# Column sums of the rounded context from GpSimd pair sums, with a split first weight slice and a shorter row-scale chain

## The chip, the cores and the metric

The kernel runs on one NeuronCore of a Trainium2 chip. The metric is the device time of one execution in microseconds (us). Five engines take part, each working through its own program in order and waiting on semaphores: TensorE (PE; its weight loads are listed as PEld), VectorE (DVE), ScalarE (ACT), GpSimd (POOL) and SyncE (SP), which issues most of the DMAs.

## The reference

Two blocks over `x` (2 x 256 rows of 512) and a context `ctx` (2 x 512 rows of 512):

```python
x = x + L0_xattn(layernorm(x), ctx)   # q1 = fake_quant(x1), q2 = fake_quant(ctx); q1 @ q2
x = x + L0_ffn(layernorm(x))          # x @ W.T + top-2-of-8 LoRA experts, rank 16
x = x + L1_xattn(layernorm(x), ctx)   # softmax((x Wq.T + bq)(ctx Wk.T + bk).T * scale) @ ctx
x = x + L1_ffn(layernorm(x))          # x @ W.T + bias + sum of 16 scaled rank-16 updates
```

Here `fake_quant(v) = (clip(round(v / s + z), 0, 255) - z) * s`, and `layernorm` has no weights. With whole numbers a and c (rounded value minus 128) the first product is s1 s2 (a - n1)(c - n2), so it needs a @ c, the column sums of c over the 512 context rows, and the row sums of a.

## The kernel before, in words

The 512 rows of x are four tiles of 128 (two per batch element); a context batch element is four tiles of 128 rows. Everything is resident; each engine's program is written out by hand as a list of steps, and semaphores count results. The order of that list is the schedule: an engine that waits holds back everything behind it.

Stages, in the order in which TensorE passes them:

1. **Warm-up and M.** 32 small matmuls on constants (L952), then M = Wq.T Wk for the third stage, 16 products of 128x512 in f32 (`m_slice`, L959, two instructions each). M fills TensorE while the first layer's data arrive; it is cut into pieces placed between the steps of the first layer.
2. **First layer.** DVE takes the row statistics of x (`l0_row_statistics`, `moments`), POOL makes the inverse root and from it scale and offset (`affine`: L316, then L334, L335, L336), ACT scales and rounds x to int32 (`rows_scaled`, L437), DVE clips it and subtracts 128 into bf16 (`l0_round`, L683). The context goes the same way in four halves (`ctx_scaled`, L445; `ctx_round`, L688, into `cq`). PE transposes a row pair (`turn_quantised(b)`, L984), ACT copies the result out of PSUM (`aqT_evac(b)`, L455), PE multiplies (`quantised(t)`, L1002, four matmuls a tile) and adds up rows (`sums(t)`, L1009; they wait for both copies, `aqT_ready >= 2`). The column sums are a matmul of a ones matrix with each of the four context tiles (`column_sums(b)`, L992, four matmuls of 128x512 in bf16, all of one batch element into one bank). DVE then forms `base(t)` = x plus the column-sum term (L706), `row_sums` (L701) and `x1(t)` (L712).
3. **Second layer norm and ffn.** For each tile: statistics on DVE, inverse root and offset on POOL (`norm_rows`, L316 and L324), y on ACT (`normalised`, L475), transposes on PE (`turn`, L1026), copy on ACT (`yT_evac`, L481) and remainder on DVE (`rows_low`, L720). The products use a high and a low part of each operand: three matmuls for one (`three`, L943 to L945). `first_layer(t)` (L1041, L1044) makes router and LoRA inputs, `main(t, ks)` the main product. `turn(LN2, 0)` waits for `row_sums`, `turn(LN2, 1)` for all four `base`, since they write the banks that these read; `first_layer(0)` and `first_layer(1)` wait for `x1(2)` and `x1(3)` for the same reason.
4. **Router, experts, folding of the 16 updates into one weight, attention, last layer,** in the same style. POOL makes the low parts of all operands (`low`, L341).

SP issues the transfers in one list (`weights`, `rows`, `context`, L252 to L292): Wq slice 0, the vector of constants, slices 1, x, context, and so on; ACT issues Wk slice 0 (L432).

```python
def column_sums(b):
    if b == 1:
        pe.wait_ge(S["base_ready"], TPB)
    for c in range(CT):
        pe.wait_ge(S["cq_ready"], 2 * b + c // 2 + 1)
        ins = mm(bank[SB_BANK][:], ones_b[:], cq[:, b, c, :], start=c == 0, stop=c == CT - 1)
    ins.then_inc(S["sb_done"], 1)
```

Of the kernel before, what the change touches and what calls it, by code (L numbers as in the profile page):

```python
# [31 lines left out]
BF16 = mybir.dt.bfloat16  # L32
# [57 lines left out]
def two_blocks(nc, x_d, ctx_d, ctxT_d, wq_d, wk_d, wT_d, la_d, lb_d, w1T_d, a_d, b_d, bias_d, vecs_d, out_d):  # L90
    es = ExitStack()
    with es:
# [51 lines left out]
        p_l = [sb(f"p_l{i}", [P, CT, P], F32R, place["cq"] + (2 + i) * CT * P * 4) for i in range(2)]  # L144
        cu = [sb(f"cu{b}", [P, CT, D], I32) for b in range(BATCH)]
# [34 lines left out]
        aff = sb("aff", [P, 2, NT])  # L180
# [19 lines left out]
        sm = sb("sm", [P, 5, NT])  # L200
        assert free[0] <= nc.sbuf_usable_end, free[0]
# [3 lines left out]
        def V(name, rows=slice(0, P)):  # L205
            return vecs[rows, VECS[name]]

        names = """d_vecs d_la d_wT d_lb d_w1T d_a d_b d_bias d_out
            id_ready rstd_ready vq_ready vu_ready cq_ready la_lo wT_lo eb_ready ctx_lo cT_lo weff_lo shift_prod resb_ready
            x_u ctx_u m_hi u_sb aqT_ready la_hi wT_hi ctx_hi cT_hi yT_hi tmp_sb hr_ready gex_ready  # L210
            ea_hi eb_hi lb_hi ea_lo eb_lo lb_lo tmpT_hi tmpT_lo fold_sb weff_hi q_hi shift_sum probs p_hi
            consts nmr_ready var_ready aff_ready aq_ready m_lo c_ready sa_read base_ready x1_ready y_ready yT_lo
# [17 lines left out]
        WARM, WARM_BANK = 32, 7  # L230
# [22 lines left out]
        def _(sp):  # L253
            def weights(k):
                sp.dma_start(wq[:, k, :], wq_d[:, k, :]).then_inc(d_wq[k], 16)
                if k > 0:
                    sp.dma_start(wk[:, k, :], wk_d[:, k, :]).then_inc(d_wk[k], 16)
# [37 lines left out]
        def _(pool):  # L295
# [31 lines left out]
            def affine(b):  # L327

                tiles = slice(b * TPB, (b + 1) * TPB)
                inverse_root(LN1 + b * TPB, TPB)  # L330
                if b == 0:
                    pool.wait_ge(S["consts"], 1)
                pool.wait_ge(S["rstd_ready"], roots[0])
                own.then(nc.gpsimd.tensor_scalar(aff[:, 0, tiles], rstd[:, tiles], con[:, 0:1], None, ALU.mult))  # L334
                own.then(nc.gpsimd.tensor_tensor(nmean[:, tiles], mv[:, tiles, 0], aff[:, 0, tiles], ALU.mult))  # L335
                nc.gpsimd.tensor_scalar(aff[:, 1, tiles], nmean[:, tiles], -1.0, V("zero")[:, 0:1], ALU.mult, ALU.add)\  # L336
                    .then_inc(S["aff_ready"], 1)
# [39 lines left out]
            affine(0)  # L377
            affine(1)
            low("la_hi", 1, "la_lo", la_l, la, la_h)
            norm_rows(LN2 + 0, TPB)  # L380
            wT_low(0)
# [19 lines left out]
            for i in range(3):  # L401
                cT_low(i)
# [3 lines left out]
            cT_low(4)  # L406
            pool.wait_ge(S["c_done"], 1)
            pool.wait_ge(S["u_sb"], 1)
            shift_products(0)
            weff_sum(0)  # L410
            norm_rows(LN3 + TPB, TPB)
            shift_products(1)
            cT_low(5)
            shift_products(2)
            weff_sum(1)
            shift_products(3)
            cT_low(6)
            cT_low(7)
            weff_sum(2)
            weff_sum(3)  # L420
            for i in range(2, BATCH * CT):
                ctx_low(i)
            for m in range(KT):
                weff_low(m)
            pool.wait_ge(S["d_bias"], 16)
            for t in range(NT):
                norm_rows(LN4 + t, 1)
                biased(t)

        @block.scalar  # L430
        def _(act):
            act.dma_start(wk[:, 0, :], wk_d[:, 0, :]).then_inc(d_wk[0], 16)  # L432

            def rows_scaled(t):

                act.wait_ge(S["aff_ready"], t // TPB + 1)
                nc.scalar.activation(qi[t][:], x[:, t, :], ACT.Relu, bias=aff[:, 1, t:t + 1], scale=aff[:, 0, t:t + 1])\  # L437
                    .then_inc(S["x_u"], 1)
# [136 lines left out]

# [5 lines left out]
            for i in range(KT, BATCH * KT):  # L581
                cT_high(i)
            fold_evac(1)
            normalised(LN3, 0)
            normalised(LN3, 1)
            fold_evac(2)
            act.wait_ge(S["u_done"], 1)
            nc.scalar.copy(u_bc[:], bank[U_BANK][:]).then_inc(S["u_sb"], 1)
            yT_evac(LN3, 0)
            yT_evac(LN3, 1)  # L590
# [9 lines left out]
            shift(2)  # L600
            shift(3)
            q_evac(1)
            for i in range(2, BATCH * CT):
                ctx_high(i)
            softmax(0)
            weff_high(0)
            weff_high(1)
# [5 lines left out]
            p_evac(1)  # L613
            softmax(3)
            p_evac(2)
# [3 lines left out]
            for t in range(1, NT):  # L619
                normalised(LN4, t)  # L620
                yT_evac(LN4, t)

        @block.vector
        def _(dve):
# [4 lines left out]
            def constants():  # L629
# [7 lines left out]
                own.then(ts(con[:, 5:7], con[:, 2:4], con[:, 4:5], -1.0, ALU.mult, ALU.mult))  # L637
                ts(con[:, 7:8], con[:, 5:6], con[:, 3:4], -float(D), ALU.mult, ALU.mult).then_inc(S["consts"], 1)
# [3 lines left out]
            def bias_rows(to, w, d_w, bias, sem, k):  # L642

                dve.wait_ge(d_w[k], 16)
                if k == 0:
# [29 lines left out]


# [53 lines left out]
            moments((LN1 + 0, LN1 + 1))  # L730
            ctx_round(0)
            dve.wait_ge(S["aff_ready"], 1)
# [6 lines left out]
            moments((LN1 + 2, LN1 + 3))  # L739
            query_bias_rows(2)  # L740
            ctx_round(2)
            base(0)
            ctx_round(3)
            base(1)
            l0_round(2)
            l0_round(3)
# [5 lines left out]
            base(2)  # L752
            base(3)
            row_sums()
# [5 lines left out]
            res_statistics(LN2, 3, "x1_ready")  # L760
            moments((LN2 + 2, LN2 + 3))
            m_low(0)
            m_low(1)
            m_low(2)
            m_low(3)


            iota_at, gb1_at = (bank[H_BANK][:, NT * HID + at:NT * HID + at + n] for at, n in ((0, EXPERTS), (EXPERTS, HID)))
# [3 lines left out]

# [8 lines left out]

# [5 lines left out]

# [6 lines left out]

# [5 lines left out]
            router_in(2)  # L800
            router_normalised(0)
            router_in(3)
# [11 lines left out]
            for t in range(NT):  # L814
                ts(gd[:, t:t + 1], gmax[:, t, 1:2], gmax[:, t, 0:1], None, ALU.subtract).then_inc(S["gd_ready"], 1)
# [3 lines left out]

            dve.wait_ge(S["gex_ready"], 2)  # L820
            inverse = own.mark(nc.vector.reciprocal(rden[:], gden[:]))

# [18 lines left out]

# [4 lines left out]

# [4 lines left out]

# [5 lines left out]

# [6 lines left out]

# [6 lines left out]

# [6 lines left out]

# [5 lines left out]

# [51 lines left out]
        def _(pe):  # L936
# [17 lines left out]
            def m_slice(k, ms=range(KT)):  # L954

                pe.wait_ge(d_wq[k], 16)
                pe.wait_ge(d_wk[k], 16)
                for m in ms:
                    ins = mm(bank[m][:], wq[:, k, m * P:(m + 1) * P], wk[:, k, :], start=k == 0, stop=k == KT - 1)  # L959
                    if k == KT - 1:  # L960
                        ins.then_inc(S["m_done"], 1)
# [196 lines left out]
            for t in range(NT):  # L1158
                sums(t)
            quantised(2)  # L1160
            quantised(3)
            turn(LN2, 0)
            turn(LN2, 1)
            first_layer(0)
            main(0, range(0, 2))
            first_layer(1)
# [13 lines left out]

# [4 lines left out]

# [11 lines left out]
            for t in range(NT):  # L1197
                lora(t)
            fold(1, range(4, 6))
            fold(2)  # L1200
            turn(LN3, 0)
            fold(3, range(3))
            key_bias()
# [87 lines left out]
```

## Time and profile before

| what | us |
|---|---|
| median of 3 runs (111.88 to 112.85) | 112.3 |
| the profiled execution, its own time | 111.9 |
| span of its trace, first to last instruction | 110.1 |
| TensorE busy in that span | 104.8 |

The profile is of one execution; it took 1.8 us more than its span, and lies 0.4 us below the median. In timeline rows the columns are start, duration, engine, line, operation, output <- input, number of instructions merged into the row, and in brackets the engine's idle time before it with what ended it. Ends of matmuls are modelled and overlap the next one, so the spacing of starts says more than a single duration. In a group row, "10.2, 1290" is busy us in total and mean ns of one.

### The profile page before, as it was taken

What the parts mean: (1) busy time and instruction counts of PE and PEld (TensorE: products, weight loads), DVE (VectorE), ACT (ScalarE), POOL (GpSimd) and SP (SyncE); (2) the same over time, 40 slices, a digit from 0 to 9 for tenths busy, and PEclk for the clock granted to TensorE, in tenths of its full rate; (3) what the DMA queues carried; (4) which work ended last, traced back from release to release, by engine and by line L of the source; (5) the groups of instructions that cost most, each with busy time, mean ns of one, the idle gap of its engine ahead of it and who ended that gap; (6) DMA issues with size and microseconds to landing.
All of it is one profiled execution on the core that took longest, in us unless ns stands there. A gap on an engine that the chain in (4) does not pass through costs nothing.

```text
span 110.1 us, 1679 instructions
## 1 busy us (share of the span) xinstructions
PE 104.8 (95%) x573; PEld 80.8 (73%) x575; DVE 69.0 (63%) x194; ACT 60.5 (55%) x111; POOL 70.3 (64%) x85
## 2 busy tenths in 40 slices
PE   5999999997999998989999999999999999999990
PEld 5844444453788985768779999988887888888890
DVE  0286489799798787878946073553055864784441
ACT  0003996674998944548594794597473344243200
POOL 4002305258799969995689999999999257266000
DMA  2999999999930030000000000000000000001152
GB/s 71 276 341 324 409 406 415 409 418 414 420 152 0 0 95 1 9 0 0 0 0 0 3 6 0 0 0 0 0 0 6 0 3 0 0 0 55 40 191 95
DMA packets 4568, 12.55 MB, mean 114 GB/s; under 512 B 592, under 2 KB 1360, under 8 KB 4048
## 3 DMA queue, kind: packets, MB, share of 16 engines
q1 hardware_dynamic: 4416, 12.19, 29.4%
q10 hardware_dynamic: 144, 0.26, 0.7%
q8 instruction: 4, 0.07, 0.3%
q14 instruction: 4, 0.03, 0.1%
HBM read 11.40 MB, written 1.05 MB: 113 GB/s over the span
## 4 chain that ended last, share of the span: by engine, by line
PE 65%; ACT 10%; DVE 8%; DMA 6%; POOL 4%; issue 2%; SPq 2%; DVEq 0%; ACTq 0%
PE bank L943 12%; PE bank L945 12%; PE bank L944 12%; DMA ctx<-in_ctx 6%; PE bank L1076 5%; PE bank L1026 4%; PE bank L1105 3%; PE bank L1102 3%; PE bank L1101 3%; POOL rstd L316 3%; ACT qi L437 3%; DVE st L665 2%; ACT cu L445 2%; PE bank L1124 2%; ACT y L475 1%
## 5 line engine op out<-in xcount | busy, mean ns | idle before, releaser
L316 POOL TENSOR_TENSOR rstd<-ve,mhalf 128x2 f32<-128x2 f32 (+1 forms) x13 | 9.2, 711 | 24.7 <-DVE ve L674 23.6
L959 PE MATMUL bank<-wk,wq 128*128 128x512 f32 x32 | 15.6, 632 | 0.0
L720 DVE TENSOR_TENSOR yT_l<-bank,yT_h 128x512 fp32r<-128x512 f32 x12 | 8.0, 689 | 11.0 <-ACT yT_h L481 10.9
L475 ACT ACTIVATE y<-res,nmr,rstd 128x512 f32<-128x512 f32 x12 | 9.5, 813 | 7.6 <-POOL nmr L324 7.6
L959 PEld LDWEIGHTS bank<-wk,wq 128*128 128x128 f32 x32 | 6.3, 205 | 6.7 <-issue 6.3
L481 ACT CAST yT_h<-bank 128x512 fp32r<-128x512 f32 x12 | 6.7, 588 | 7.6 <-PE bank L1026 7.4
L341 POOL TENSOR_TENSOR cT_l<-cT,cT_h 128x512 fp32r<-128x512 f32 x8 | 10.2, 1290 | 0.0
L341 POOL TENSOR_TENSOR ctx_l<-ctx,ctx_h 128x512 fp32r<-128x512 f32 x8 | 10.1, 1287 | 0.0
L665 DVE BATCH_NORM_STATS2 st<-res 128x6 f32<-128x512 f32 x12 | 8.1, 688 | 0.2
L1101 PE MATMUL bank<-yT_h,m_h 128*128 128x256 f32 x32 | 8.1, 285 | 0.0
L1102 PE MATMUL bank<-yT_h,m_l 128*128 128x256 f32 x32 | 8.0, 282 | 0.0
L1026 PEld LDWEIGHTS bank<-ident,y 128*128 128x128 f32 x48 | 5.6, 140 | 2.9 <-ACT y L475 2.1
L1026 PE MATMUL bank<-ident,y 128*128 128x128 f32 x48 | 7.0, 276 | 0.6 <-ACT y L475 0.5
L943 PE MATMUL bank<-weff_h,yT_h 128*128 128x512 f32 (+1 forms) x20 | 7.2, 361 | 0.0
L945 PE MATMUL bank<-weff_h,yT_l 128*128 128x512 f32 (+1 forms) x20 | 7.0, 349 | 0.0
L944 PE MATMUL bank<-weff_l,yT_h 128*128 128x512 f32 (+1 forms) x20 | 7.0, 348 | 0.0
L445 ACT ACT_TABLE_LOAD x1 | 1.3, 1283 | 10.0 <-DMA ctx<-in_ctx 10.0
L943 PE MATMUL bank<-wT_h,yT_h 128*128 128x512 f32 x16 | 6.7, 421 | 0.0
L943 PE MATMUL bank<-ctx_h,p_h 128*128 128x512 f32 x16 | 6.6, 414 | 0.0
L943 PE MATMUL bank<-cT_h,q_h 128*128 128x512 f32 x16 | 6.3, 397 | 0.0
L945 PE MATMUL bank<-ctx_h,p_l 128*128 128x512 f32 x16 | 6.3, 394 | 0.0
L945 PE MATMUL bank<-wT_h,yT_l 128*128 128x512 f32 x16 | 6.3, 392 | 0.0
(162 smaller groups left out, 293.5 us busy)
## 6 DMA issues: line engine op xcount, KB each, us to landing
ctx<-in_ctx SPq DMA_DIRECT2D x4, 512.0 KB, 8.9
cT<-in_ctxT SPq DMA_DIRECT2D x2, 1024.0 KB, 11.5
wq<-in_wq SPq DMA_DIRECT2D x4, 256.0 KB, 5.9
x<-in_x SPq DMA_DIRECT2D x2, 512.0 KB, 7.4
wT<-in_wT SPq DMA_DIRECT2D x1, 1024.0 KB, 12.7
w1T<-in_w1T SPq DMA_DIRECT2D x1, 1024.0 KB, 13.6
wk<-in_wk SPq DMA_DIRECT2D x3, 256.0 KB, 7.6
out<-res SPq DMA_DIRECT2D x3, 256.0 KB, 2.0
```

The costliest lines, as they stand in the source:

```text
L316: nc.gpsimd.tensor_tensor(rstd[:, i:i + n], ve[:, i:i + n], mhalf[:, 0:n], ALU.pow)\
L341: nc.gpsimd.tensor_tensor(lo, raw, hi.bitcast(F32), ALU.subtract).then_inc(S[lo_sem], 1)
L475: nc.scalar.activation(y[t][:], res[:, t, :], ACT.Identity, bias=nmr[:, i:i + 1], scale=rstd[:, i:i + 1])\
L665: made[i] = own.mark(nc.vector.bn_stats(st[:, i, :], row))
L720: tt(yT_l[:, :, t, :], bank[TILE_BANK[t]][:].rearrange("p (k t) -> p k t", k=KT), yT_h[:, :, t, :].bitcast(F32), ALU.subtract).then_inc(S[ ...
L943: mm(out, sh, mh, start=first and i == 0, stop=False)
L944: mm(out, sh, ml, start=False, stop=False)
L945: ins = mm(out, sl, mh, start=False, stop=last and i == n - 1)
L959: ins = mm(bank[m][:], wq[:, k, m * P:(m + 1) * P], wk[:, k, :], start=k == 0, stop=k == KT - 1)
L1026: ins = nc.tensor.transpose(to[:, k * P:(k + 1) * P], y[t][:, k * P:(k + 1) * P], ident[:])
L1101: mm(to, m_h[:, k, cols], high[:, k, :], start=k == 0, stop=False)
L1102: mm(to, m_l[:, k, cols], high[:, k, :], start=False, stop=False)
```

## The change

- `column_sums(b)` multiplies the ones matrix with two tiles `cs` instead of four tiles `cq`. `cs` is the sum of a pair of `cq` tiles in bf16, made by POOL (`pair_sum(i)`, four of them, each after its `ctx_round(i)`), placed behind `affine(0)` and `affine(1)`.
- `affine` is one inverse root and one `tensor_scalar` per tile; DVE provides the negated mean and folds the quantiser's scale into the variance (`l0_moments`), and ACT takes `rstd` as scale. `aff_ready` counts tiles.
- Wq slice 0 comes in two pieces: 128 columns first, from SP; the other 384 from ACT behind Wk slice 0. `m_slice(0)` starts on the first piece. The warm-up has 24 matmuls instead of 32.
- ACT runs an activation on a constant at the start, which loads its table then.
- The step lists of all engines are reordered.

```diff
-        WARM, WARM_BANK = 32, 7
+        WARM, WARM_BANK = 24, 7
...
+                if k == 0:
+                    sp.dma_start(wq[:, 0, 0:P], wq_d[:, 0, 0:P]).then_inc(S["d_wq_first"], 16)
+                else:
+                    sp.dma_start(wq[:, k, :], wq_d[:, k, :]).then_inc(d_wq[k], 16)
...
+                pool.wait_ge(S["nmean_ready"], b + 1)
+                for t in range(b * TPB, (b + 1) * TPB):
+                    nc.gpsimd.tensor_scalar(aff[:, t:t + 1], nmean[:, t:t + 1], rstd[:, t:t + 1], V("zero")[:, 0:1],
+                                            ALU.mult, ALU.add).then_inc(S["aff_ready"], 1)
+
+            def pair_sum(i):
+
+                b, h = divmod(i, CT // 2)
+                pool.wait_ge(S["cq_ready"], i + 1)
+                nc.gpsimd.tensor_tensor(cs[:, b, h, :], cq[:, b, 2 * h, :], cq[:, b, 2 * h + 1, :], ALU.add)\
+                    .then_inc(S["cs_ready"], 1)
...
+            wT_low(0)
             norm_rows(LN2 + 0, TPB)
-            wT_low(0)
...
+            act.dma_start(wq[:, 0, P:D], wq_d[:, 0, P:D]).then_inc(d_wq[0], 16)
+
+            act.wait_ge(S["id_ready"], 1)
+            nc.scalar.activation(spare[:], ones[:, 0:1], ACT.Relu)
...
+                ts(ve[:, tiles], mv[:, tiles, 1], EPS, con[:, 8:9], ALU.add, ALU.mult).then_inc(S["var_ready"], TPB)
+                ts(nmean[:, tiles], mv[:, tiles, 0], -1.0, None, ALU.mult).then_inc(S["nmean_ready"], 1)
...
-                for c in range(CT):
-                    pe.wait_ge(S["cq_ready"], 2 * b + c // 2 + 1)
-                    ins = mm(bank[SB_BANK][:], ones_b[:], cq[:, b, c, :], start=c == 0, stop=c == CT - 1)
+                for c in range(CT // 2):
+                    pe.wait_ge(S["cs_ready"], CT // 2 * b + c + 1)
+                    ins = mm(bank[SB_BANK][:], ones_b[:], cs[:, b, c, :], start=c == 0, stop=c == CT // 2 - 1)
...
-            column_sums(1)
-            turn_quantised(1)
-            m_slice(3, range(2, 4))
...
+            m_slice(3, range(2, 4))
+            turn_quantised(1)
+            sums(0)
+            sums(1)
+            quantised(2)
+            sums(2)
+            sums(3)
+            quantised(3)
             column_sums(1)
             turn(LN2, 0)
```

TensorE before, from the column sums of batch element 0 to the first transposes of the second layer norm (`ones_b` with `cq`: column sums; `ident_b` with `qb`: turn_quantised; `wk,wq`: M; `aqT` with ones: sums; `cq,aqT`: quantised):

```order
L992 MATMUL bank<-cq,ones_b 128x512 x4
L1002 MATMUL bank<-cq,aqT_117 128x512 x8
L959 MATMUL bank<-wk,wq 128x512 x2
L992 MATMUL bank<-cq,ones_b 128x512 x4
L984 MATMUL bank<-ident_b,qb 128x128 x8
L959 MATMUL bank<-wk,wq 128x512 x2
L1009 MATMUL bank<-ones_b,aqT_117 128x1 x8
L1009 MATMUL bank<-ones_b,aqT_118 128x1 x8
L1002 MATMUL bank<-cq,aqT_118 128x512 x8
L1026 MATMUL bank<-ident,y_95 128x128 x4
```

The same place of TensorE in the change:

```order
L1029 MATMUL bank<-cs,ones_b 128x512 x2
L1039 MATMUL bank<-cq,aqT_118 128x512 x8
L996 MATMUL bank<-wk,wq 128x512 x4
L1021 MATMUL bank<-ident_b,qb 128x128 x8
L1046 MATMUL bank<-ones_b,aqT_118 128x1 x8
L1039 MATMUL bank<-cq,aqT_119 128x512 x4
L1046 MATMUL bank<-ones_b,aqT_119 128x1 x8
L1039 MATMUL bank<-cq,aqT_119 128x512 x4
L1029 MATMUL bank<-cs,ones_b 128x512 x2
L1063 MATMUL bank<-ident,y_96 128x128 x4
```

The column sums of batch element 1 moved from ahead of the second turn_quantised to behind the last product, and the last two pieces of M moved from behind that turn to ahead of it.

VectorE in the change, from the last two roundings of x and ctx to the remainders of the second layer norm (`qb`, `cq`: roundings; `res<-bank,con,res`: x1; `res<-bank,con,x`: base; `sa`: row_sums; `yT_l`: rows_low):

```order
L732 TENSOR_SCALAR qb<-qi_106 128x512
L737 TENSOR_SCALAR cq<-cu_87 128x1024
L732 TENSOR_SCALAR qb<-qi_107 128x512
L761 SCALAR_TENSOR_TENSOR res<-bank,con,res 128x512 x2
L704 BN_STATS st<-res 128x6 x2
L710 BN_AGGR mv<-st 128x2 x2
L713 TENSOR_SCALAR ve<-mv 128x1 x2
L755 SCALAR_TENSOR_TENSOR res<-bank,con,x 128x512
L750 TENSOR_SCALAR sa<-bank,con 128x4
L755 SCALAR_TENSOR_TENSOR res<-bank,con,x 128x512
L761 SCALAR_TENSOR_TENSOR res<-bank,con,res 128x512 x2
L769 TENSOR_TENSOR yT_l<-bank,yT_h 128x4x128 x2
```

Before, the last rounding of ctx stood three rows higher, between base(0) and base(1), and `sa` behind both last bases; base(2), base(3), x1(2), x1(3) and the two remainders follow one another in both.

GpSimd in the change, from the first inverse root to the offsets of the second layer norm (`cs`: pair_sum):

```order
L320 TENSOR_TENSOR rstd<-ve,mhalf 128x2
L337 TENSOR_SCALAR aff<-nmean,rstd,vecs 128x1 x2
L344 TENSOR_TENSOR cs<-cq 128x512 x2
L320 TENSOR_TENSOR rstd<-ve,mhalf 128x2
L337 TENSOR_SCALAR aff<-nmean,rstd,vecs 128x1 x2
L344 TENSOR_TENSOR cs<-cq 128x512 x2
L349 TENSOR_TENSOR la_hl<-la_f,la_hl 128x4x160
L349 TENSOR_TENSOR wT_l<-wT,wT_h 128x512
L320 TENSOR_TENSOR rstd<-ve,mhalf 128x2
L328 TENSOR_SCALAR nmr<-mv,rstd 128x1 x2
```

Four pair sums and one `wT_l` now stand ahead of the inverse root of the second layer norm; the two short steps between root and `aff` are gone.

## Rows read from the trace of the kernel before

**Rows 1.** Busy time by stage (the windows), two late stretches; PE first
```profile
32.00:58.00 26.00, 25.30 (x134) 20.19 (x134) 20.55 (x76) 17.61 (x37) 22.09 (x25) 1.00 0.04 11
58.00:104.00 46.00, 46.00 (x269) 40.12 (x268) 24.50 (x59) 24.78 (x51) 35.56 (x36) 1.00 0.02 7
```

**Rows 2.** Timeline of TensorE, 21 to 27 us
```profile
21.02 1.03 PE L992 MATMUL bank<-cq,ones_b 128*128 128x512 bf16 x4
21.88 0.67 PE L984 MATMUL bank<-ident_b,qb 128*128 128x128 bf16 x8
22.39 1.94 PE L959 MATMUL bank<-wk,wq 128*128 128x512 f32 x4
24.25 0.55 PE L1009 MATMUL bank<-ones_b,aqT 128*128 128x1 bf16 x16
24.67 1.89 PE L1002 MATMUL bank<-cq,aqT 128*128 128x512 bf16 x7
27.07 1.36 PE L1026 MATMUL bank<-ident,y 128*128 128x128 f32 x8 [0.51 <-ACT y L475]
```

**Rows 3.** Timeline of VectorE, 24 to 30 us
```profile
24.93 1.40 DVE L706 SCALAR_TENSOR_TENSOR res<-bank,con,x 128x512 f32<-128x512 f32 x2
26.25 0.27 DVE L701 TENSOR_SCALAR sa<-bank,con 128x4 f32<-128x4 f32 x1
26.44 1.40 DVE L712 SCALAR_TENSOR_TENSOR res<-bank,con,res 128x512 f32<-128x512 f32 x2
28.38 1.40 DVE L720 TENSOR_TENSOR yT_l<-bank,yT_h 128x512 fp32r<-128x512 f32 x2 [0.54 <-ACT yT_h L481]
```

**Rows 4.** Timeline of ScalarE: the second copy of aqT
```profile
23.20 1.00 ACT L455 COPY aqT<-bank 128x1024 bf16<-128x1024 bf16 x1
```

**Rows 5.** Timeline of TensorE, 29 to 33 us: first main product, first_layer(1), main product again
```profile
29.64 0.43 PE L943 MATMUL bank<-wT_h,yT_h 128*128 128x512 f32 x1
...
31.07 0.74 PE L1041 MATMUL bank<-la_hl,yT_h 128*128 128x320 f32 x4
31.65 0.57 PE L1044 MATMUL bank<-la_hl,yT_l 128*128 128x160 f32 x4
...
32.06 0.43 PE L943 MATMUL bank<-wT_h,yT_h 128*128 128x512 f32 x1
```

**Rows 6.** Timeline of TensorE: warm-up matmuls, then weight loads of M
```profile
1.26 3.59 PE L952 MATMUL bank<-ones_b 128*128 128x128 bf16 x32 [1.26 <-POOL ones_b L300]
...
5.83 0.34 PEld L959 LDWEIGHTS bank<-wk,wq 128*128 128x128 f32 x1 [0.52 <-issue]
...
6.69 0.27 PEld L959 LDWEIGHTS bank<-wk,wq 128*128 128x128 f32 x1 [0.52 <-issue]
...
7.63 0.19 PEld L959 LDWEIGHTS bank<-wk,wq 128*128 128x128 f32 x1 [0.24 <-issue]
```

**Rows 7.** DMA issues: queue, count, KB each, us from issue to landing
```profile
wk<-in_wk ACTq DMA_DIRECT2D x1, 256.0 KB, 4.0
```

**Rows 8.** GpSimd groups by shape: busy us, mean ns
```profile
L341 POOL TENSOR_TENSOR cT_l<-cT,cT_h 128x512 fp32r<-128x512 f32 x8 | 10.2, 1290 | 0.0
...
L388 POOL TENSOR_SCALAR eb<-eb,vecs 128x512 f32<-128x512 f32 x2 | 1.5, 770 | 0.0
```

**Rows 9.** Timeline of GpSimd and VectorE around 42 us
```profile
42.17 1.30 DVE L649 SCALAR_TENSOR_TENSOR vu<-wq,vecs,vu 128x512 f32<-128x512 f32 x1
...
42.89 1.73 POOL L341 TENSOR_TENSOR lb_l<-lb,lb_h 128x512 fp32r<-128x512 f32 x1
```

**Rows 10.** Timeline, 13 to 18 us: roundings on VectorE, first products on TensorE
```profile
13.84 0.76 DVE L683 TENSOR_SCALAR qb<-qi 128x512 bf16<-128x512 int32 x2
...
15.11 0.69 DVE L688 TENSOR_SCALAR cq<-cu 128x1024 bf16<-128x1024 int32 x1 [0.52 <-ACT cu L445]
...
17.58 1.89 PE L1002 MATMUL bank<-cq,aqT 128*128 128x512 bf16 x8
```

**Rows 11.** VectorE group by shape: the same operation as vu at L649, undisturbed
```profile
L649 DVE SCALAR_TENSOR_TENSOR vq<-wk,vecs,vq 128x512 f32<-128x512 f32 x3 | 2.2, 750 | 0.0
```

More of the change, by code:

```diff
@@ L400, in _ @@
             ctx_low(1)
-            for i in range(3):
-                cT_low(i)
+            cT_low(0)
+            cT_low(1)
+            cT_low(2)
             norm_rows(LN3, 1)
@@ L419, in _ @@
             weff_sum(2)
+            ctx_low(2)
+            ctx_low(3)
+            ctx_low(4)
+            ctx_low(5)
+            weff_low(0)
+            ctx_low(6)
             weff_sum(3)
[L421 to L424, printed above, removed]
+            ctx_low(7)
+            weff_low(1)
             pool.wait_ge(S["d_bias"], 16)
-            for t in range(NT):
-                norm_rows(LN4 + t, 1)
-                biased(t)
+            norm_rows(LN4 + 0, 1)
+            weff_low(2)
+            weff_low(3)
+            norm_rows(LN4 + 1, 1)
+            biased(0)
+            biased(1)
+            norm_rows(LN4 + 2, 1)
+            biased(2)
+            norm_rows(LN4 + 3, 1)
+            biased(3)
         @block.scalar
@@ L580, in _ @@
             fold_evac(0)
-            for i in range(KT, BATCH * KT):
-                cT_high(i)
+            cT_high(4)
+            cT_high(5)
+            cT_high(6)
+            cT_high(7)
+            normalised(LN3, 0)
             fold_evac(1)
-            normalised(LN3, 0)
             normalised(LN3, 1)
-            fold_evac(2)
             act.wait_ge(S["u_done"], 1)
@@ L589, in _ @@
             yT_evac(LN3, 0)
+            fold_evac(2)
             yT_evac(LN3, 1)
@@ L600, in _ @@
             shift(2)
+            q_evac(1)
             shift(3)
-            q_evac(1)
-            for i in range(2, BATCH * CT):
-                ctx_high(i)
+            ctx_high(2)
+            ctx_high(3)
+            ctx_high(4)
+            weff_high(0)
+            ctx_high(5)
+            ctx_high(6)
+            ctx_high(7)
+            weff_high(1)
             softmax(0)
-            weff_high(0)
-            weff_high(1)
             softmax(1)
@@ L618, in _ @@
             yT_evac(LN4, 0)
-            for t in range(1, NT):
-                normalised(LN4, t)
-                yT_evac(LN4, t)
+            normalised(LN4, 1)
+            yT_evac(LN4, 1)
+            normalised(LN4, 2)
+            yT_evac(LN4, 2)
+            normalised(LN4, 3)
+            yT_evac(LN4, 3)
         @block.vector
@@ L644, in bias_rows @@
                 dve.wait_ge(d_w[k], 16)
+                if k == 0 and bias == "bk":
+                    dve.wait_ge(S["d_wq_first"], 16)
                 if k == 0:
@@ L674, in moments, with l0_moments @@
                     ts(ve[:, i:i + 1], mv[:, i, 1:2], EPS, None, ALU.add).then_inc(S["var_ready"], 1)
+            def l0_moments(b):
+                tiles = slice(b * TPB, (b + 1) * TPB)
+                for t in range(b * TPB, (b + 1) * TPB):
+                    own.need(made[t])
+                    made[t] = own.mark(nc.vector.bn_aggr(mv[:, t, :], st[:, t, :]))
+                own.need(made[b * TPB + TPB - 1])
+                ts(ve[:, tiles], mv[:, tiles, 1], EPS, con[:, 8:9], ALU.add, ALU.mult).then_inc(S["var_ready"], TPB)
+                ts(nmean[:, tiles], mv[:, tiles, 0], -1.0, None, ALU.mult).then_inc(S["nmean_ready"], 1)
             def l0_row_statistics(t):
@@ L752, in _ @@
             base(2)
+            row_sums()
             base(3)
-            row_sums()
             x1(2)
@@ L1196, in _ @@
             turn_experts(1)
-            for t in range(NT):
-                lora(t)
+            lora(0)
+            lora(1)
+            lora(2)
+            lora(3)
             fold(1, range(4, 6))
             fold(2)
+            key_bias()
             turn(LN3, 0)
             fold(3, range(3))
-            key_bias()
             turn(LN3, 1)
```

76 lines of the change are left out of this document (37 added, 39 removed).

## The prediction

> **What bounds the kernel now.** I read the windows first. From 58 to 104 us TensorE is busy for all 46.00 us, and from 32 to 58 for 25.30 of 26.00 [rows 1]: behind 32 us whatever TensorE loses or gains earlier is passed on almost whole, and at most 0.7 us of waiting is there to be given back. So the question is only when TensorE stands at a given instruction near 32 us. The timeline of TensorE, next, shows matmuls close together from 21 to 26.56 us, then a wait of 0.51 for y [rows 2]. Two things set this place: TensorE's own work up to 26.56, and the chain through statistics, root and y. The timeline of VectorE, read last, shows that behind base(2) at 24.93 the steps base, base, row_sums, x1, x1 run to 27.84 and the two remainders from 28.38 to 29.78 [rows 3]. TensorE needs those remainders for its first products of the ffn. In the kernel before base(2) is early, as its column sums were done by 21.88 + a drain, three us before.
>
> **The change part by part.**
>
> Column sums. Four matmuls started at 21.02 and the next kind at 21.88 [rows 2], so one costs 0.215 on TensorE. Four of eight go: 0.86 off TensorE's work. Four pair sums come onto GpSimd. The trace has no bf16 sum there. From below: 0.77 for 512 elements with one tensor input; the two-input f32 sum of the same shape is 1.29 [rows 8]; from above 1.73, one such sum beside VectorE work [rows 9]. I take 1.29, the same operation and shape, and keep 0.77 and 1.73 as ends. TensorE waits for these sums, not for `cq`: before, the second rounding for batch element 0 ended at 15.80 and the first product started at 17.58 behind four column sums (0.86), so TensorE came to the column sums at 16.72 [rows 10]. With 1.29 on 15.80 the pair sum is there at 17.1, 0.4 late; but the earlier ScalarE (below) moves that rounding by up to a us, so I take this wait as 0 here.
>
> The new place of M and of the second column sums. This is where I see the loss. TensorE comes to the second turn_quantised not at 21.88 but at 21.88 - 6 x 0.215 (two column sums fewer for batch element 0, four not yet done) + 4 x 0.43 (two more pieces of M, whose instructions step by 0.43, 7.63 and on [rows 6]) = 22.31. The turn takes 0.67 [rows 2], the copy on ScalarE 1.00 [rows 4], so `aqT` is there at about 24.05, and the next instruction, the row sums, waits for just that copy. Before, the pieces of M from 22.39 to 24.2 covered the same copy; now nothing stands between, and TensorE is idle for a us. From the row sums on, the work is as before: 24.25 to 26.56 [rows 2] becomes 24.07 to 26.38. Then the two column sums, 0.43: done at 26.8.
>
> VectorE behind it. base(2) waits for that: 26.85 in place of 24.93 [rows 3]. Before, base(2) to the end of x1(3) took 27.84 - 24.93 = 2.91, so x1(3) ends at 29.76 and the remainders, 0.70 each, at 30.45 and 31.1. TensorE meanwhile waits for row_sums (first transposes 27.85, before 27.07), for base(3) (second transposes 28.45) and for the remainders: first_layer(0) ends its low part 0.41 behind 30.45, first_layer(1) takes 0.58 + 0.41 (31.07 to 31.65 to 32.06 [rows 5]): 31.86. The main product starts there. Before, at 32.06 TensorE had done as much and six matmuls of the main product too, which took from 29.64 to 31.07, 1.43 [rows 5]. So 31.86 + 1.43 - 32.06 = **1.2 us later**.
>
> The first slice of Wq and the warm-up. Wk slice 0, still 256 KB, landed 4.0 us after issue [rows 7], and TensorE's first product needs it too. A smaller first piece of Wq may let it land sooner; from below nothing is gained, from above the 8 warm-up matmuls left out: at 0.11 each (32 in 3.59, up to 4.85 [rows 6]) 0.9 us. The early products run at half rate: loads step by 0.86 from 5.83 to 6.69 and by 0.47 on the mean to 7.63 [rows 6], which are the two levels, 1.2 and 2.4 GHz, though the windows print 1.00 as granted clock. If the rise stays at the same time, an earlier start is worth half: 0 to 0.45. I take 0.2. Wq's other piece now goes behind Wk on ScalarE's queue, one more issue there at a time when ScalarE has nothing else to do; SP's first transfer is smaller and the others behind it go through a little sooner. VectorE's first `vu` waits for both pieces, and VectorE idles before x lands, which takes that.
>
> Early table load and shorter scale chain. They bring the roundings of x and ctx forward by about one us on ScalarE and VectorE. I cost this at nothing: the work that hides it is TensorE's M, which is dense up to 26.56, and base(2), which waits for TensorE. Were M not the cover, the next late thing would be the root of the second layer norm, which now stands behind four pair sums, `la_l` and one `wT_l` on GpSimd; its y is needed at 27.85 in place of 27.07 before, so it has 0.8 us of room.
>
> Reordered lists behind 32 us. The key-bias product ahead of the third layer norm's first transposes fills part of a wait there; the router chain keeps its wait. I take 0.2 back of the 0.7 that exists, bounds 0 and 0.7. SP holds the two context transposes until all four roundings are done, about a us later than before; they serve the scores only.
>
> **Sum.** 1.2 - 0.2 - 0.2 = +0.8 us on the profiled execution's 111.9: 112.7. That execution lies 0.4 below the median of 112.3, so I put the forecast at 113.1. A measurement of this kernel can tell about 1%, 1.1 us, from no change; +0.8 is inside that.
>
> **A rule weighed.** An undisturbed VectorE sum of this kind takes 0.75 [rows 11]; `vu` at 42.17 took 1.30 while GpSimd worked on two f32 inputs, and GpSimd's `lb_l` behind it 1.73 in place of 1.29 [rows 9]: each lost about half a us. The Trainium skill (SBUF — State Buffer, "Who interferes with whom") says that GpSimd shares one pair of SBUF ports with VectorE, that a VectorE operation with two SBUF inputs or in a two-port mode (it counts tensor_scalar among those that can enter one) contends for it, and that whoever comes second waits for the whole instruction. The rows agree for the two-input case; for the roundings, tensor_scalar with one input, no row here decides. By the rows alone the pair sums cost VectorE next to nothing; by the rule each can hold up a rounding, which is the first rival.
>
> **Rivals.**
>
> Ports: the pair sums hold up the roundings of batch element 0 (chance 0.17; slower). Place: 13.8 to 17 us. A pair sum of 1.29 that starts before `qb` delays both `qb`, the first turn (which before followed `qb` at once [rows 10]) and the second rounding of ctx; the second pair sum, behind it, delays the first column sums. It decides as soon as `qb` for tile 1 comes after TensorE's arrival, or the second pair sum after 16.7. Price: one to two pair sums less what the earlier ScalarE gives, 0.5 to 1.6, say +1.2 on the forecast: 114.3. For it: rows 9. Against it: everything before it starts about a us earlier.
>
> Clock: the warm-up now ends after 24 matmuls, at 1.26 + 24 x 0.11 = 3.95 [rows 6]; if Wk lands no sooner than before (4.0 us after its issue [rows 7], just ahead of 4.85), TensorE rests for 0.8 us, and the rate may double later than it did at about 6.7. Every further us at half rate costs 0.5. If it came as long behind the first product as it came before behind the first warm-up matmul (6.7 - 1.26 = 5.4), it would come at about 10, for 1.7 more: 114.8. Chance 0.13. The Trainium skill (TensorE: Matmul & The Clock Gate, "Part 1: The HAM clock gate") has the low rate as the default which activity releases; no run shown here has such a rest.
>
> Even: the head start counts fully (0.45), the late waits close (0.6), and the loss at 32 us is 1.0: within 0.2 of 112.3. Chance 0.17.
>
> The removed work shows in full: TensorE loses 0.86 of matmuls, the start comes 0.9 sooner, and base(2) is not on the path, so about 1.3 off: 111.0. For it, TensorE's density. Against it, VectorE's list, which has base(2) ahead of x1(2) and both remainders. Chance 0.1.
>
> **How the numbers follow.** The forecast has 0.43, with its own range 112.5 to 113.8; about a third of that lies above 113.4, the 1% line. Slower by over 1%: 0.14 + ports 0.15 + clock 0.12 = 0.41. Faster: the last rival and a little of the even case, 0.12. Within 1%: 0.47. The range: 111.4 leaves out most of the last rival, 114.6 part of ports and clock.
>
> **What would show it.** Right: in the profile after, TensorE idle for about one us between the second turn_quantised and the row sums, released by ScalarE's copy; base(2) released by TensorE at 26 to 27; transposes of the second layer norm waiting for VectorE; remainders ending near 31; main products starting near 32, 1.2 later than the matching one before; dense work from 58 on. Wrong: base(2) before 25.5; a wait of the first column sums for GpSimd, or pair sums over 1.5 (ports); load steps of 0.86 lasting beyond 8 us (clock); y of the second layer norm later than row_sums.

## The result, and the profile after

| | before | after |
|---|---|---|
| median of 4 runs each, us | 112.09 (111.85 to 112.85) | 113.25 (112.72 to 113.7) |
| profiled execution, us | 111.9, span 110.1 | 112.72, span 110.9 |

The ratio is 1.0108, with an interval of 1.0061 to 1.0154: the change makes the kernel about 1.2 us slower. The profiled execution alone is 0.82 us slower. Ratios here and below leave out four slow runs (one each of e4, e5, e6 and e10, over 1.5% above the fastest of the same kernel), while medians hold all runs.

First the windows of after. Behind each window and its length stand the busy us and instruction counts of PE, PEld, DVE, ACT and POOL, then the granted clock, the DMA share and GB/s:

```profile
21.00:32.00 11.00, 8.37 (x63) 5.29 (x62) 9.13 (x20) 7.48 (x13) 8.12 (x9) 1.00 0.93 380
32.00:58.00 26.00, 25.43 (x134) 20.34 (x133) 21.06 (x80) 17.55 (x38) 22.15 (x24) 1.00 0.04 12
58.00:104.00 46.00, 46.00 (x270) 40.21 (x270) 23.73 (x59) 25.41 (x53) 36.04 (x37) 1.00 0.00 1
```

and the one window of before that was not shown ahead of the prediction:

```profile
21.00:32.00 11.00, 10.32 (x70) 6.61 (x70) 10.16 (x25) 8.84 (x16) 7.58 (x8) 1.00 0.96 389
```

The late stretches are as they were [rows 1]. The loss is in the eleven microseconds from 21 to 32: TensorE is idle for 2.63 us there, before for 0.68. Which waits these are, the timeline of TensorE after shows:

```profile
22.19 0.61 PE L1021 MATMUL bank<-ident_b,qb 128*128 128x128 bf16 x8
23.90 0.35 PE L1046 MATMUL bank<-ones_b,aqT 128*128 128x1 bf16 x8 [1.10 <-ACT aqT L483]
24.12 1.02 PE L1039 MATMUL bank<-cq,aqT 128*128 128x512 bf16 x4
...
26.04 0.59 PE L1029 MATMUL bank<-cs,ones_b 128*128 128x512 bf16 x2
27.76 1.29 PE L1063 MATMUL bank<-ident,y 128*128 128x128 f32 x8 [1.12 <-DVE sa L750]
...
30.24 0.68 PE L1081 MATMUL bank<-la_hl,yT_l 128*128 128x160 f32 x4 [0.23 <-DVE yT_l L769]
...
31.79 0.43 PE L978 MATMUL bank<-wT_h,yT_h 128*128 128x512 f32 x1
...
33.22 0.39 PE L978 MATMUL bank<-wT_h,yT_h 128*128 128x512 f32 x1
```

Read it from above. Behind the second turn_quantised nothing covers ScalarE's copy: 1.10 us. Then the chain that was covered before is open: column sums at 26.04, the base on VectorE, row_sums, and only then the first transposes: 1.12 us. The main product's seventh matmul starts at 33.22, and the one that answers to it at 32.06 [rows 5]: 1.16 us late. The same stretch of VectorE after shows the other side of it (ScalarE's copy and the root on GpSimd with it):

```profile
22.84 1.01 ACT L483 COPY aqT<-bank 128x1024 bf16<-128x1024 bf16 x1 [0.39 <-PE bank L1021]
...
25.59 0.70 POOL L320 TENSOR_TENSOR rstd<-ve,mhalf 128x2 f32<-128x2 f32 x1
...
26.68 0.75 DVE L755 SCALAR_TENSOR_TENSOR res<-bank,con,x 128x512 f32<-128x512 f32 x1 [1.87 <-PE bank L1029]
...
27.34 0.27 DVE L750 TENSOR_SCALAR sa<-bank,con 128x4 f32<-128x4 f32 x1
27.53 0.74 DVE L755 SCALAR_TENSOR_TENSOR res<-bank,con,x 128x512 f32<-128x512 f32 x1
...
28.19 1.40 DVE L761 SCALAR_TENSOR_TENSOR res<-bank,con,res 128x512 f32<-128x512 f32 x2
...
29.51 1.28 DVE L769 TENSOR_TENSOR yT_l<-bank,yT_h 128x512 fp32r<-128x512 f32 x2
```

base(2) starts at 26.68 where it started at 24.93 [rows 3], and VectorE waits 1.87 us for it. From there to the end of x1(3) it takes 2.91 us, as before; the wait of 0.54 that stood ahead of the remainders [rows 3] is gone.

### The profile page after: what moved, and what is told of

Its sections match the earlier page's. It is cut to its first block, busy times and chain, and to the rows that moved or that the text cites. A ratio compares the mean times of both kernels' runs of the same rounds, so it can differ in the third digit from the quotient of the medians.

```text
span 110.9 us, 1666 instructions
## 1 busy us (share of the span) xinstructions
PE 103.1 (93%) x563; PEld 79.5 (72%) x563; DVE 70.4 (63%) x195; ACT 60.8 (55%) x112; POOL 75.1 (68%) x87
## 3 DMA queue, kind: packets, MB, share of 16 engines
HBM read 11.40 MB, written 1.05 MB: 112 GB/s over the span
## 4 chain that ended last, share of the span: by engine, by line
PE 74%; DVE 9%; DMA 5%; ACT 3%; POOL 3%; issue 2%; SPq 1%; DVEq 0%; POOLq 0%
PE bank L978 12%; PE bank L980 12%; PE bank L979 12%; DMA x<-in_x 5%; PE bank L1113 5%; PE bank L996 5%; PE bank L1063 4%; PE bank L1142 3%; PE bank L1139 3%; PE bank L1138 3%; PE bank L1039 3%; POOL rstd L320 2%; PE bank L1161 2%; DVE vu L688 1%; DVE res L761 1%
## 5 line engine op out<-in xcount | busy, mean ns | idle before, releaser
L996 PE MATMUL bank<-wk,wq 128*128 128x512 f32 x32 | 15.1, 621 | 0.4 <-DMA wk<-in_wk 0.4
L473 ACT ACTIVATE cu<-ctx,vecs,con 128x1024 int32<-128x1024 f32 x4 | 4.8, 1233 | 6.6 <-DMA ctx<-in_ctx 6.6
L344 POOL TENSOR_TENSOR cs<-cq 128x512 bf16<-128x512 bf16 x4 | 4.7, 1184 | 3.0 <-DVE cq L737 3.0
L349 POOL TENSOR_TENSOR wT_l<-wT,wT_h 128x512 fp32r<-128x512 f32 x4 | 5.1, 1285 | 2.1 <-ACT wT_h L486 2.1
```

The costliest lines, as they stand in the source:

```text
L349: nc.gpsimd.tensor_tensor(lo, raw, hi.bitcast(F32), ALU.subtract).then_inc(S[lo_sem], 1)
```

## The experiments

Three theories stood against each other. *Order*: the loss is TensorE's new order. *Ports*: the pair sums on GpSimd hold up VectorE. *GpSimd's list*: the root of the second layer norm comes late, behind the pair sums and a `wT_l`. The kernels ran in three groups, e1 to e4, e5, e6, e8 and e9, and the rest, each beside the kernel before (medians 112.15, 112.07 and 112.09). The changed kernel did not run in them, so compare by the ratios to the kernel before; after's is 1.0108.

**e4: the order alone.** The kernel before, with only the change's order on TensorE; four column sums still read `cq`.

```diff
+            m_slice(3, range(2, 4))
+            turn_quantised(1)
+            sums(0)
+            sums(1)
+            quantised(2)
+            sums(2)
+            sums(3)
+            quantised(3)
             column_sums(1)
-            turn_quantised(1)
-            m_slice(3, range(2, 4))
-            for t in range(NT):
-                sums(t)
-            quantised(2)
-            quantised(3)
```

> The kernel before with nothing but TensorE's order of the change at that place: all of m_slice(3) ahead of turn_quantised(1), row sums and products alternating, column_sums(1) (its four matmuls) last. No pair sums, no other edit. Theory L: TensorE waits about 1.0 for the copy, base(2) starts near 27.7 in place of 24.9, the main product about 2.1 later; time 114.1. Rivals P and G: no change from the kernel before, 112.1.

Measured: 114.88 us, ratio 1.0234 [1.0183, 1.0284], a little above the 114.1 that the order theory expected. Timeline of TensorE and VectorE:

```profile
24.35 0.35 PE L1009 MATMUL bank<-ones_b,aqT 128*128 128x1 bf16 x8 [1.10 <-ACT aqT L455]
...
26.49 1.03 PE L992 MATMUL bank<-cq,ones_b 128*128 128x512 bf16 x4
27.55 1.41 DVE L706 SCALAR_TENSOR_TENSOR res<-bank,con,x 128x512 f32<-128x512 f32 x2 [2.56 <-PE bank L992]
...
29.30 1.06 PE L1026 MATMUL bank<-ident,y 128*128 128x128 f32 x8 [1.78 <-DVE sa L701]
```

The same two waits, with no pair sum in the program. The order by itself costs about 2.6 us by the ratio, more than the whole change; the other parts give back about 1.4 of it. The two timelines show where: the first transposes start at 29.30 in e4 and at 27.76 in after. Of these 1.54 us, 0.45 is the earlier second turn (22.64 and 22.19), 0.42 the two column-sum matmuls instead of four between that turn and base(2), and 0.67 the place of row_sums on VectorE, ahead of base(3) (1.75 and 1.08 us from base(2) to the transposes).

**e1, e2, e3: the order mended.** e1 is the changed kernel with the second column sums directly behind the second turn, while ScalarE copies; e2 has the root ahead of `wT_low(0)` on GpSimd; e3 has both.

```diff
             turn_quantised(1)
+            column_sums(1)
             sums(0)
...
             quantised(3)
-            column_sums(1)
```

```diff
-            wT_low(0)
             norm_rows(LN2 + 0, TPB)
+            wT_low(0)
```

> The changed kernel with one line of TensorE's list moved: column_sums(1) right behind turn_quantised(1), in the gap that waits for ScalarE's copy. Theory L (the loss is the order on TensorE: M's last pieces no longer cover the copy, and base(2) waits for column sums at the very end): base(2) starts near 24.8 in place of 26.7 us, the next late thing is the root of the second layer norm, the main product starts about 0.8 earlier; time about 112.4, within 0.4 of the kernel before. Rival P (pair sums on GpSimd hold up VectorE through the shared ports, and that is the loss): no change from the changed kernel, 113.2.

> The changed kernel with GpSimd's norm_rows(LN2, first pair) ahead of wT_low(0), as it stood before. Rival G (the longer GpSimd list makes y of the second layer norm late, and that is the loss): the root comes 0.8 earlier and the time falls by 0.8 to 112.4. Theory L: the root and y come 0.8 earlier, but the first transposes still wait for row_sums at 27.7; no change, 113.2 +- 0.2.

> Both edits of the two runs before: column_sums(1) in the gap, and the root ahead of wT_low(0). Theory L with the root as next in line: base(2) near 24.8 and y from 25.9, so the main product starts about 1.6 earlier than in the changed kernel; time about 111.6, 0.5 below the kernel before. Rivals P and G alone: 113.2 and 112.4.

Measured: e1 112.44 us (ratio 1.0036 [1.0, 1.0072]); e2 113.91 (1.0143 [1.0094, 1.0192]); e3 111.62 (0.9956 [0.993, 0.9981]). e1 and e3 came in time as the order theory has it. e2 gains nothing, so the late root was not what TensorE waited for; it came out above both expectations. The trace of after agrees: y of the first tile is done at 27.50 (26.69 + 0.81), row_sums at 27.61. Once the column sums stand in the gap the root does count. In e1 base(2) follows the moments without a wait, and TensorE's next wait is for y, whose root stands behind a `wT_l` (timeline of e1, three engines). base(2) starts at 25.62, not near 24.8 as expected: in this profile ScalarE waited for ctx until 11.33 us, in after until 9.70, and the first turn came 1.05 us later.

```profile
25.25 1.27 POOL L349 TENSOR_TENSOR wT_l<-wT,wT_h 128x512 fp32r<-128x512 f32 x1
...
25.62 0.74 DVE L755 SCALAR_TENSOR_TENSOR res<-bank,con,x 128x512 f32<-128x512 f32 x1
...
26.49 0.70 POOL L320 TENSOR_TENSOR rstd<-ve,mhalf 128x2 f32<-128x2 f32 x1
...
28.45 1.36 PE L1063 MATMUL bank<-ident,y 128*128 128x128 f32 x8 [1.20 <-ACT y L503]
```

**e5: no pair sums.** The changed kernel without them; column sums over four tiles again.

```diff
-            pair_sum(0)
-            pair_sum(1)
...
-                    ins = mm(bank[SB_BANK][:], ones_b[:], cs[:, b, c, :], start=c == 0, stop=c == CT // 2 - 1)
+                    ins = mm(bank[SB_BANK][:], ones_b[:], cq[:, b, c, :], start=c == 0, stop=c == CT - 1)
```

> The changed kernel without the pair sums: GpSimd does not make them, and each batch's column sums read the four tiles of the rounded context again (eight 0.215 us products instead of four). Everything else of the change stays. If the loss is in TensorE's order (the base of row tile 2 waits for column sums that stand behind the row sums), the second column sums take 0.43 us longer at the very place that the chain waits for, and VectorE's vu and qb at 12 to 14 us, free of the GpSimd pair sum beside them, win back the 0.34 and 0.33 us that TensorE waited: 113.4 us, between 113.1 and 113.7. If the pair sums on GpSimd cost VectorE what was lost, this is faster than the changed kernel by 0.8 us or more: 112.4 us or less. vu at 12.2 us should take 0.75 us instead of 1.63 by either.

Measured: 113.59 us, ratio 1.0121 [1.0048, 1.0195]. That is as the order theory expected; the ports theory, which wanted 112.4 or less, falls as the cause of the loss. Yet its mechanism is there. The timeline of after, from 12 to 17 us and at 20 us:

```profile
12.16 1.16 POOL L344 TENSOR_TENSOR cs<-cq 128x512 bf16<-128x512 bf16 x1
12.23 1.63 DVE L688 SCALAR_TENSOR_TENSOR vu<-wq,vecs,vu 128x512 f32<-128x512 f32 x1 [0.57 <-POOL aff L337]
...
13.79 0.75 DVE L732 TENSOR_SCALAR qb<-qi 128x512 bf16<-128x512 int32 x2
14.26 0.73 PE L1021 MATMUL bank<-ident_b,qb 128*128 128x128 bf16 x8 [0.34 <-DVE qb L732]
...
14.60 0.69 DVE L737 TENSOR_SCALAR cq<-cu 128x1024 bf16<-128x1024 int32 x1
...
14.82 1.94 PE L996 MATMUL bank<-wk,wq 128*128 128x512 f32 x4
...
16.60 0.10 PEld L1029 LDWEIGHTS bank<-cs,ones_b 128*128 128x128 bf16 x1 [0.33 <-POOL cs L344]
...
20.12 0.83 DVE L732 TENSOR_SCALAR qb<-qi 128x512 bf16<-128x512 int32 x1 [0.43 <-ACT qi L465]
```

and the same without pair sums, in e5, down to the second turn and base(2):

```profile
12.27 0.75 DVE L684 SCALAR_TENSOR_TENSOR vu<-wq,vecs,vu 128x512 f32<-128x512 f32 x1 [0.57 <-POOL aff L337]
12.94 0.99 DVE L728 TENSOR_SCALAR qb<-qi 128x512 bf16<-128x512 int32 x2
...
13.99 0.40 PE L1017 MATMUL bank<-ident_b,qb 128*128 128x128 bf16 x4 [0.18 <-DVE qb L728]
14.23 1.94 PE L992 MATMUL bank<-wk,wq 128*128 128x512 f32 x4
...
14.64 0.69 DVE L733 TENSOR_SCALAR cq<-cu 128x1024 bf16<-128x1024 int32 x1 [0.70 <-ACT cu L469]
...
20.16 0.43 DVE L728 TENSOR_SCALAR qb<-qi 128x512 bf16<-128x512 int32 x1 [0.44 <-ACT qi L461]
...
22.02 0.61 PE L1017 MATMUL bank<-ident_b,qb 128*128 128x128 bf16 x8
...
26.94 0.75 DVE L751 SCALAR_TENSOR_TENSOR res<-bank,con,x 128x512 f32<-128x512 f32 x1 [2.50 <-PE bank L1025]
```

`vu` takes 0.75 instead of 1.63 and `qb` at 20 us 0.43 instead of 0.83. The 0.85 us that VectorE wins at 13 us ends in a wait of 0.70 for ScalarE: the next rounding starts at 14.64 against 14.60. So for VectorE's own list the hold-up is mostly slack. For TensorE it is not, since `qb` lies on its chain. The pieces of M behind the first turn start at 14.23 in e5 and at 14.82 in after, with x there at the same time in both (first statistics at 8.37 and 8.35). In the kernel before they start at 14.94:

```profile
14.94 1.94 PE L959 MATMUL bank<-wk,wq 128*128 128x512 f32 x4
```

So in these profiles the rest of the change brings TensorE 0.71 us forward at this place, and the pair sums take 0.59 of it back. Against that stand the matmuls saved, 0.43 us for each batch element: the second turn starts at 22.02 in e5 and at 22.19 in after, base(2) at 26.94 and 26.68. In the changed order the pair sums thus come out 0.26 us ahead, less than these medians can tell.

**e6, e7: the head start.** e6 is the changed kernel with 32 warm-up matmuls. e7 is the kernel before with the split first slice and 24 warm-up matmuls.

```diff
-        WARM, WARM_BANK = 24, 7
+        WARM, WARM_BANK = 32, 7
```

> The changed kernel with 32 warm-up products again instead of 24, so that the first product of the M block starts near 4.85 us instead of 4.36, as in the kernel before. If that head start is already eaten by TensorE's wait for qb (0.34 us) and for the first pair sums (0.33 us), the time is that of the changed kernel or up to 0.2 us more: 113.3 us. If the head start is worth what it shows at 4 us, 0.5 us more: 113.75 us.

> The kernel before with only the change's head start: Wq's first slice in two pieces and 24 warm-up products, nothing else. TensorE starts its first product near 4.35 us instead of 4.85. If what follows is set by VectorE's roundings, which wait for x and ctx and not for TensorE, TensorE only waits longer for qb at 14 us and for y at 27 us: no change, 112.0 us, within 0.2 of the kernel before. If the head start reaches the end, 111.6 us.

Measured: e6 112.93 us (1.0073 [1.003, 1.0116]), below both its expectations; e7 112.13 (1.0017 [0.9982, 1.0052]), as expected for no change. Neither shows a gain from the earlier start. The timeline of TensorE in e7 shows where it goes:

```profile
4.61 9.02 PE L966 MATMUL bank<-wk,wq 128*128 128x512 f32 x20 [0.61 <-DMA wk<-in_wk]
...
14.57 0.73 PE L991 MATMUL bank<-ident_b,qb 128*128 128x128 bf16 x8 [0.94 <-DVE qb L688]
```

The twenty pieces of M are through at 13.63 and TensorE waits 0.94 for `qb`. The roundings follow x and ctx, not TensorE; in this profile x was also 0.4 us later than in the kernel before (first statistics at 8.89 and 8.50).

**e8: a better version.** e3, with x1(0) in the 0.43 us in which VectorE waited for ScalarE.

```diff
             base(1)
+            x1(0)
             l0_round(2)
             ctx_round(3)
             l0_round(3)
-            x1(0)
```

> The changed kernel with the second column sums behind the second turn and the root ahead of the low part of wT (111.6 us as measured), and x1 of row tile 0 moved on VectorE ahead of the rounding of row tile 2, into the 0.43 us in which VectorE waits for ScalarE there. If the path from the base of row tile 2 to the turn of LN2 is VectorE's list, everything behind it starts up to 0.4 us sooner and the time is 111.25 us, between 111.0 and 111.5. If instead the column sums or the row sums end that stretch, 111.6 us.

> The version with the second column sums behind the second turn, the root ahead of wT's low part and x1 of row tile 0 earlier, once more, beside the next one on the same chip: 111.2 us, between 110.9 and 111.5.

Measured: 111.22 us (0.9891 [0.983, 0.9952]), and again 111.07 (0.9915 [0.9882, 0.9947]): as expected, and faster than both kernels. Whether it is faster than e3 (0.9956) is less sure, as the intervals overlap. TensorE in the timeline of the second profile:

```profile
22.71 0.71 PE L1029 MATMUL bank<-cs,ones_b 128*128 128x512 bf16 x2
...
23.97 0.35 PE L1046 MATMUL bank<-ones_b,aqT 128*128 128x1 bf16 x8 [0.56 <-ACT aqT L483]
...
30.00 0.43 PE L978 MATMUL bank<-wT_h,yT_h 128*128 128x512 f32 x1
```

The main product starts at 30.00 instead of 31.79, and the profiled execution took 110.91 instead of 112.72: what is won by 30 us is there at the end. In the first profile of e8 (111.85 us) x landed late: VectorE's first statistics began at 9.28 instead of 8.32 and the main product at 30.88.

**e9: roundings ahead of `vu` (failed).** e3, with `vu` behind the two `qb`.

```diff
-            dve.wait_ge(S["aff_ready"], 2)
-            key_bias_rows(2)
             l0_round(0)
             l0_round(1)
+            key_bias_rows(2)
```

> The same 111.6 us version, with VectorE's third key-bias step (vu at 12.4 us, 1.63 us beside the first pair sum) moved behind the two roundings qb of the first batch and its wait for the row scales taken out of use. If the pair sum's hold on vu is what delays qb and with it the first turn, TensorE's wait for qb goes from between 0.34 and 1.0 us to under 0.3 us, of which the wait for the second pair sum takes back a part: 111.2 us, between 110.9 and 111.5. If the pair sums hold nothing up that counts, 111.6 us or more.

Measured: 111.65 us, ratio 0.9965 [0.9927, 1.0002]: no gain over e3. The timeline of e9, 12 to 18 us, of GpSimd, VectorE and TensorE:

```profile
12.72 1.16 POOL L344 TENSOR_TENSOR cs<-cq 128x512 bf16<-128x512 bf16 x1
...
13.33 1.17 DVE L732 TENSOR_SCALAR qb<-qi 128x512 bf16<-128x512 int32 x2 [1.09 <-ACT qi L465]
...
14.22 0.73 PE L1020 MATMUL bank<-ident_b,qb 128*128 128x128 bf16 x8 [0.70 <-DVE qb L732]
...
17.15 0.39 PE L1028 MATMUL bank<-cs,ones_b 128*128 128x512 bf16 x1 [0.43 <-POOL cs L344]
```

The two `qb` took 1.17 us instead of 0.75: the pair sum now holds up `qb` itself. The first column sums wait 0.43 us for the second pair sum. Taken from one instruction, the hold went to the next.

**e10: e8 without the pair sums.** The edits of e5 on e8.

> That version without the pair sums: the column sums read four tiles of the rounded context again, 0.86 us instead of 0.43, now in the 1.0 us in which ScalarE copies the turned rows, where TensorE has nothing else to do. If the pair sums only hold up VectorE's vu and qb (1.63 instead of 0.75 us, 0.83 instead of 0.43) and save nothing that counts once the sums stand in that gap, this is faster by 0.2 to 0.6 us: 110.8 us. If the saved products count even there (the first batch's sums are not in a gap, 0.43 us more), the two offset each other: 111.2 us, or up to 0.2 more.

Measured: 111.25 us, ratio 0.9918 [0.9884, 0.9952]; e8 beside it 0.9915. The 110.8 us of the first expectation did not come; the time is that of the second, in which hold-up and saved matmuls offset each other. For the second batch element the timeline of TensorE in e10 shows that four column sums fit under the copy, with 0.24 us of waiting left:

```profile
23.19 1.03 PE L1025 MATMUL bank<-cq,ones_b 128*128 128x512 bf16 x4
24.45 0.35 PE L1042 MATMUL bank<-ones_b,aqT 128*128 128x1 bf16 x8 [0.24 <-ACT aqT L479]
```

So the pair sums bring nothing that can be seen in the mended order either. For the first batch element the offset is not shown by this profile, in which M took longer at the start (twenty pieces in 10.26 us, 9.31 in e8's second profile); and below some 0.4 us the two kernels can't be told apart. What e8 gains over the kernel before is left to the early table load, the shorter scale chain and the lists; no run takes these apart.

## Why the prediction was right

| step | predicted | measured |
|---|---|---|
| second turn_quantised starts | 22.31, the head start not counted | 22.19 |
| TensorE idle for the copy | about 1 | 1.10 |
| base(2) starts | 26.85 | 26.68 |
| x1(3) ends | 29.76 | 29.59 |
| remainders end | 31.1 | 30.79 |
| main product starts | 31.86 | 31.79 |
| lag there | 1.2, with the head start 1.0 | 1.16 |
| lag at the end | 0.8 | 0.84 (last add on VectorE, 108.40 against 107.56) |
| median | 113.1 | 113.25 |

The main mechanism, M taken from the copy's cover and base(2) behind late column sums, held, and e4 and e1 confirm it from both sides: the order alone makes the loss, and one moved step takes two thirds of it back (1.0108 to 1.0036 of the kernel before). What M's place costs by itself is not shown: no run puts M back behind the turn and leaves the column sums last. What the prediction named as next in line, "the root of the second layer norm", was next: e1's 1.20 us for y, and the 0.8 us from e1 to e3, are that.

That the numbers lie so close is in part luck. At 32 us the sum had a lag of 1.0, and 1.16 was measured; behind it 0.32 came back instead of 0.2, and the two misses cancel. The sum had 0.2 of head start where e5 shows two larger terms that nearly cancel: 0.71 us gained by the first turn, and 0.59 taken back by the pair sums. The measured change of the medians is 1.16 us where +0.8 was forecast: with a fourth run the median of before is 112.09 instead of 112.3, and the profiled execution of after lies 0.53 below its median. So the result came out at 1.08% slower, just beyond the 1% line; for that the prediction gave 0.41, most of it for ports and clock, and 0.47 for within 1%.

Not every step held.

- *The pair sum* took 1.16 to 1.27 us, mean 1.18, where 1.29 was taken. Its wait was put at 0; a weight load waited 0.33 for it, but the matmul behind started only 0.06 us later than the pieces of M before it would have let it (14.82 plus four steps of 0.43 is 16.54; it started at 16.60), and in e5, without pair sums, the weight loads pause for 0.33 at that place too. So this sign of being wrong, a wait of the column sums for GpSimd, stood in the rows and meant little.
- *Roundings forward by about a us* failed. The first rounding of ctx came 1.6 us sooner (10.97 instead of 12.57), the second 0.5 (14.60 instead of 15.11 [rows 10]), `qb` not at all (13.79 instead of 13.84 [rows 10]). The second `aff` ended at 12.20, in before at 12.22: the shorter chain has fewer instructions, but they took longer beside VectorE's rounding (in e1, with VectorE idle, the second `aff` ended at 11.81). And `vu`, ahead of `qb`, was held up by the pair sum. ScalarE's `qi` did begin 0.5 sooner (11.92 instead of 12.44), but VectorE came to it late. The step was costed at nothing because M was to hide it. That premise failed: M was through at 13.92, and TensorE waited 0.34 for `qb`.
- *The head start* was 0.49 us at the first product (4.36 instead of 4.85), as Wk landed 3.5 us after issue instead of 4.0 [rows 7]; the bounds were 0 and 0.9. Its worth was taken as 0.2. By the second turn TensorE was 0.12 ahead (22.31 less 22.19), but e5 shows that this is what the pair sums left of 0.71, and in e7 the head start by itself is eaten entirely.
- *Given back behind 32 us*: 0.32 (1.16 less 0.84) instead of 0.2, nearly all of it by 60 us, where a query matmul starts at 60.00 against 59.19.

Of the rivals, ports was true as a mechanism: `qb` came after TensorE, by 0.34 us, and the pair sums held the first turn up by 0.59, which is about half a pair sum. As a price it was wrong: it put one to two pair sums less what the earlier ScalarE gives at 0.5 to 1.6, and here the gain of the rest of the change, 0.71, was the larger part. And e5 and e10, without the pair sums, are no faster. The even case (within 0.2 of 112.3) and the removed work in full (111.0) fell with the measured 113.25. The clock rival fell: TensorE rested 0.35 us behind the warm-up instead of 0.8, and the loads of M stepped by 0.43, the 2.4 GHz level, from 6.03 us on:

```profile
4.33 0.50 PEld L996 LDWEIGHTS bank<-wk,wq 128*128 128x128 f32 x2 [0.59 <-DMA wq<-in_wq]
5.34 0.34 PEld L996 LDWEIGHTS bank<-wk,wq 128*128 128x128 f32 x1 [0.52 <-DMA wq<-in_wq]
6.03 0.19 PEld L996 LDWEIGHTS bank<-wk,wq 128*128 128x128 f32 x1 [0.35 <-issue]
6.46 0.19 PEld L996 LDWEIGHTS bank<-wk,wq 128*128 128x128 f32 x1 [0.24 <-issue]
```

So the rate rose sooner, not later: in the kernel before the loads still stepped by 0.86 from 5.83 to 6.69 [rows 6].

Why the removed work did not show differs by batch element. For the first, the pair sums' hold-up of 0.59 us took back more than the 0.43 saved. For the second, the 0.43 counts only because the new order put these column sums on the open chain; under the copy four matmuls cost TensorE no more than two (e10).

## What to carry to other kernels

When an order on a busy engine is changed, look for each copy or reduction of another engine that it waits for, and ask what now stands beside it: moving 0.43 us of column sums won about 0.8 us (e1), while removing 0.86 us of them shows no gain in the better order (e8 against e10). An instruction whose result another engine's list waits for belongs in front of work that nobody waits for, above all when it fits into an idle stretch. A hold-up on an engine is worth removing only as far as that engine's next wait: VectorE won 0.85 us without the pair sums and spent 0.70 of them waiting for ScalarE, and only the `qb` in between brought TensorE 0.59 forward.

## What the runs showed of the hardware

- A rounding with one input, int32 to bf16, is held up beside a GpSimd sum too: `qb` 0.83 us at 20.12 with a pair sum beside it, 0.43 without (e5). The two-input `vu` went from 0.75 to 1.63. No row of the kernel before decided the first. The Trainium skill (SBUF — State Buffer, "Who interferes with whom") has tensor_scalar among the operations that can take the ports shared with GpSimd; the trace agrees, 0.40 us for this one.
- A sum of two bf16 tiles on GpSimd took 1.16 us, hardly less than the two-input f32 operation of the same shape at 1.29 [rows 8].
- Two 128x1 steps on GpSimd (`aff`) took 0.66 us while VectorE was idle (e1) and 0.98 to 1.15 beside its roundings (e3, e6).
- With the first piece of Wq at 64 KB, Wk slice 0 landed 3.3 to 3.8 us after issue in the eleven profiles that have it; with 256 KB, 4.0 and 4.1 (before, e4).
- The landing of x moved VectorE's first statistics between 8.32 and 9.28 us in kernels with the same transfers (e8, its two profiles); a gain of some tenths at the start of this kernel can't be read from one profile.
